# Other orders of the work for the first three and the last four images of a row-attention kernel

## What was changed

The uniform steps now run from 1 to 30. What the steps before them did for images 0 to 2, and what those behind them did for the last images, is written out, with an order of its own on each engine. Three dummy matmuls (`keep_busy`) stand where six did. Image 30's `P` is placed by DMA; image 31's by VectorE still. Products `o` of images 29 and 31 go to `xT_ps`'s banks. For image 31, GpSimd and VectorE each make one half of `resT`, ScalarE and VectorE each copy one half out, and each half has its own store.

```diff
--- before.py
+++ after.py
@@ -64,8 +64,11 @@
     return 0 <= n < IMAGES
-STEPS = range(-3, IMAGES + 5)
+LAST = IMAGES - 1
+STEPS = range(1, LAST)
 def row_attention_kernel(nc, x, wq, bq, wk, bk, wv, bv, out):
@@ -170,10 +173,17 @@
             sem("prob_ready"), sem("Phi_ready"), sem("Plo_ready"), sem("PT_ready"))
         o_ready, u_ready, resT_ready = sem("o_ready"), sem("u_ready"), sem("resT_ready")
         rps_ready, res_ready = sem("rps_ready"), sem("res_ready")
+        last_resT_ready, last_res_ready = sem("last_resT_ready"), sem("last_res_ready")
+        def o_bank(n, h):
+            if real(n + 3) or n == LAST - 1:
+                return to_ps[h][:]
+            return xT_ps[:, h * 512:(h + 1) * 512]
         def placed_by_dma(n):
-            return n < IMAGES - 2
+            return n < LAST
         block = ctx.enter_context(nc.Block())
@@ -210,13 +220,22 @@
             sp.wait_ge(w_loaded, 16 * 5)
             for n in range(1, XB):
                 load(n)
+            load(XB)
             for i in STEPS:
                 place(i - 1)
                 store(i - 5)
-                if i >= 0:
-                    load(i + XB)
+                load(i + XB)
+            store(LAST - 5)
+            place(LAST - 1)
+            for n in range(LAST - 4, LAST):
+                store(n)
+            for h, semaphore in ((0, res_ready), (1, last_res_ready)):
+                sp.wait_ge(semaphore, done(LAST, 2, 0) if h == 0 else 1)
+                sp.dma_start(out_v[LAST][:, h * HALF:(h + 1) * HALF],
+                             res[:, LAST % RB, tiles(h)].rearrange("p j c -> p (j c)")).then_inc(stored[LAST % RB], 16)
             for n in range(RB):
-                sp.wait_ge(stored[n], 16 * len(range(n, IMAGES, RB)))
+                sp.wait_ge(stored[n], 16 * (len(range(n, IMAGES, RB)) + (n == LAST % RB)))
         @block.gpsimd
         def _(pool):
@@ -313,6 +332,28 @@
                                         o_scale[:], mean_var[:, n % XB, 0:1], ALU.mult,
                                         ALU.add).then_inc(resT_ready, 1)
+            rstd(0)
+            shift(0)
+            x_low(0, 0)
+            x_low(0, 1)
+            rstd(1)
+            shift(1)
+            std(0)
+            o_shifted(0)
+            x_low(1, 0)
+            rstd(2)
+            shift(2)
+            x_low(1, 1)
+            std(1)
+            o_shifted(1)
+            std(2)
+            sum_scaled(0)
+            probabilities(0)
+            x_low(2, 0)
+            rstd(3)
+            o_shifted(2)
+            shift(3)
+            x_low(2, 1)
             for i in STEPS:
                 std(i + 2)
                 p_low(i - 1)
@@ -325,6 +366,16 @@
                 o_shifted(i + 2)
                 shift(i + 3)
                 x_low(i + 2, 1)
+            p_low(LAST - 1)
+            sum_scaled(LAST)
+            probabilities(LAST)
+            result(LAST - 3, 0)
+            p_low(LAST)
+            result(LAST - 3, 1)
+            for n in range(LAST - 2, LAST):
+                result(n, 0)
+                result(n, 1)
+            result(LAST, 0)
         @block.scalar
         def _(act):
@@ -406,6 +457,19 @@
                 nc.scalar.copy(res[:, n % RB, tiles(h)].rearrange("p j c -> p (j c)"),
                                vr_ps[h][:]).then_inc(res_ready, 1)
+            x_out(0)
+            x_high(0, 0)
+            x_high(0, 1)
+            x_out(1)
+            t_out(0, 0)
+            t_out(0, 1)
+            x_high(1, 0)
+            x_high(1, 1)
+            v_high(0, 0)
+            v_high(0, 1)
+            exponent(0)
+            x_out(2)
+            t_out(1, 0)
             for i in STEPS:
                 t_out(i, 1)
                 x_high(i + 1, 0)
@@ -418,6 +482,19 @@
                 exponent(i)
                 t_out(i + 1, 0)
                 result_out(i - 4, 0)
+            t_out(LAST, 1)
+            result_out(LAST - 5, 1)
+            v_high(LAST, 0)
+            p_high(LAST - 1)
+            exponent(LAST)
+            v_high(LAST, 1)
+            result_out(LAST - 4, 0)
+            p_high(LAST)
+            result_out(LAST - 4, 1)
+            for n in range(LAST - 3, LAST):
+                result_out(n, 0)
+                result_out(n, 1)
+            result_out(LAST, 0)
         @block.tensor
         def _(pe):
@@ -522,12 +599,14 @@
                 if real(n + 3):
                     pe.wait_ge(t_ready, done(n + 3, 2, h))
+                elif n == LAST - 2:
+                    pe.wait_ge(xT_used, done(LAST))
                 else:
-                    pe.wait_ge(u_ready, done(n - 1, 2, h))
+                    pe.wait_ge(u_ready, done(n - 2, 2, h))
                 pairs = probT[:, n % PB].bitcast(F16).rearrange("p n (w e) -> p n w e", e=2)
                 for k in range(HT):
                     tile = h * HT + k
-                    to = to_ps[h][:, k * P:(k + 1) * P]
+                    to = o_bank(n, h)[:, k * P:(k + 1) * P]
                     nc.tensor.matmul(to, V_hi[:, n % VB, tile, :], pairs[:, tile, :, 0], start=True, stop=False)
                     nc.tensor.matmul(to, V_hi[:, n % VB, tile, :], pairs[:, tile, :, 1], start=False, stop=False)
                     mm = nc.tensor.matmul(to, V_lo[:, n % VB, tile, :], pairs[:, tile, :, 0], start=False, stop=True)
@@ -536,7 +615,11 @@
             def transpose_out(n, h):
                 if not real(n):
                     return
-                pe.wait_ge(resT_ready, done(n, 2))
+                if n < LAST:
+                    pe.wait_ge(resT_ready, done(n, 2))
+                else:
+                    pe.wait_ge(resT_ready, done(n, 2, 0))
+                    pe.wait_ge(last_resT_ready, 1)
                 if real(n + 4):
                     pe.wait_ge(Vlo_ready, done(n + 4, 2, h))
@@ -547,16 +630,31 @@
                     mm = nc.tensor.transpose(vr_ps[h][:, k * C:(k + 1) * C], resT[:, n % UB, j * P:(j + 1) * P], ident[:])
                 mm.then_inc(rps_ready, 1)
+            transpose_in(0, 0)
+            transpose_in(0, 1)
+            prepare()
+            statistics(0)
+            measure()
+            keep_busy(3)
+            transpose_in(1, 0)
+            transpose_in(1, 1)
+            t_product(0, 0)
+            statistics(1)
+            t_product(0, 1)
+            v_product(0, 0)
+            v_product(0, 1)
+            transpose_in(2, 0)
+            transpose_in(2, 1)
+            scores(0)
+            statistics(2)
+            t_product(1, 0)
+            t_product(1, 1)
+            transpose_in(3, 0)
             for i in STEPS:
                 transpose_in(i + 2, 1)
-                if i == -2:
-                    prepare()
                 o_product(i - 3, 0)
                 v_product(i, 0)
                 statistics(i + 2)
-                if i == -2:
-                    measure()
-                    keep_busy(6)
                 o_product(i - 3, 1)
                 v_product(i, 1)
                 scores(i)
@@ -565,6 +663,26 @@
                 t_product(i + 1, 1)
                 transpose_in(i + 3, 0)
                 transpose_out(i - 4, 1)
+            v_product(LAST, 0)
+            scores(LAST)
+            o_product(LAST - 3, 0)
+            v_product(LAST, 1)
+            o_product(LAST - 3, 1)
+            transpose_out(LAST - 4, 0)
+            transpose_out(LAST - 4, 1)
+            o_product(LAST - 2, 0)
+            o_product(LAST - 2, 1)
+            transpose_out(LAST - 3, 0)
+            transpose_out(LAST - 3, 1)
+            o_product(LAST - 1, 0)
+            o_product(LAST - 1, 1)
+            transpose_out(LAST - 2, 0)
+            transpose_out(LAST - 2, 1)
+            o_product(LAST, 0)
+            o_product(LAST, 1)
+            for n in (LAST - 1, LAST):
+                transpose_out(n, 0)
+                transpose_out(n, 1)
         @block.vector
         def _(dve):
@@ -704,10 +822,50 @@
                 dve.wait_ge(oshift_done, done(n))
                 wait(dve, resT_ready, done(n - UB, 2, h))
-                nc.vector.scalar_tensor_tensor(u[:, n % UB, half(h)], to_ps[h][:],
+                nc.vector.scalar_tensor_tensor(u[:, n % UB, half(h)], o_bank(n, h),
                                                o_shift[:, n % XB:n % XB + 1], X[:, n % XB, half(h)],
                                                ALU.add, ALU.mult).then_inc(u_ready, 1)
+            def last_result():
+                by_row = resT[:, LAST % UB].rearrange("p (j h q) -> p h j q", h=ROWS, j=TILES)
+                dve.wait_ge(u_ready, done(LAST, 2))
+                dve.wait_ge(rps_ready, done(LAST - UB, 2))
+                nc.vector.tensor_scalar(by_row[:, ROWS // 2:],
+                                        u[:, LAST % UB, half(1)].rearrange("p (h j q) -> p h j q", j=TILES, h=ROWS // 2),
+                                        o_scale[:], mean_var[:, LAST % XB, 0:1], ALU.mult,
```

(52 more changed lines are left out.)

## The program it belongs to

```python
B, H, W, C = (32, 32, 32, 128)
...
    xn = _gn(x)                      # per image and group of 4 channels: (g - mean) / sqrt(var + eps)
    q = jnp.einsum('bhwc,cf->bhwf', xn, wq) + bq
    k = jnp.einsum('bhwc,cf->bhwf', xn, wk) + bk
    v = jnp.einsum('bhwc,cf->bhwf', xn, wv) + bv
    attn = jnp.einsum('bhwc,bhvc->bhwv', k, q)
    attn = jax.nn.softmax(attn, axis=-1)
    out = jnp.einsum('bhwv,bhvc->bhwc', attn, v)
    return x + out * xn
```

## The kernel as it stood

| | before |
| --- | --- |
| time, median of 3 | 251.52 us (250.83 to 251.6) |
| the profiled execution's own time | 250.38 us |
| its span | 248.6 us |
| busy: PE / DVE / ACT / POOL | 93% / 84% / 83% / 87% |
| PE busy from 60 to 200 us | 138.20 of 140 us |
| PE busy from 15 to 20, 20 to 25 us | 3.14, 3.43 of 5 us |
| PE busy from 230 to 235, 235 to 240, 240 to 245, 245 to 249 us | 3.96, 4.22, 3.75 of 5 us, 0.00 of 4 us |
| granted TensorE clock, 10 to 15 us / all other windows looked at | 0.66 / 0.99 to 1.00 |
| `spread` product of images 1 and 2 on DVE (L622) | 0.21 us, 1.00 us |
| first product into `to_ps` of image 31 (L531) | 240.27 us |
| `resT` on POOL (L311), 128 x 512, mean | 784 ns |
| last `res` copy on ACT (L406) ends / span ends | 245.5 / 248.6 us |

### Its profile

How to read it: one execution, slowest core, us unless ns; L and a number is a source line. 1 busy time by engine, 2 the same in 40 slices (tenths; PEclk the granted TensorE clock), 3 DMA queues, 4 the chain that set the end, 5 groups by cost and what they waited for, 6 DMA issues and landing times.

```text
span 248.6 us, 11122 instructions
## 1 busy us (share of the span) xinstructions
PE 230.5 (93%) x4375; PEld 194.9 (78%) x4375; DVE 207.7 (84%) x473; ACT 206.3 (83%) x355; POOL 215.4 (87%) x364
## 2 busy tenths in 40 slices
PE   8757889999999999999999999999999999999782
PEld 4335668788888888788988888887898888888672
DVE  1737789998899899888999999998899999987890
ACT  2427998798999999889999999998989999998533
POOL 7155788999999999998999999999889999999572
PEclk9899999999999999999999999999999999999999
DMA  3840014333556654545566646464556554333564
GB/s 116 320 187 3 4 21 112 109 105 102 186 187 189 191 148 151 172 142 182 185 192 190 190 145 188 137 191 138 186 183 190 179 176 136 108 111 108 165 256 196
DMA packets 42627, 38.40 MB, mean 154 GB/s; under 512 B 34000, under 2 KB 34384, under 8 KB 42576
## 3 DMA queue, kind: packets, MB, share of 16 engines
q1 hardware_dynamic: 41856, 37.50, 47.8%
q10 hardware_dynamic: 720, 0.20, 0.3%
HBM read 16.97 MB, written 16.78 MB: 136 GB/s over the span
## 4 chain that ended last, share of the span: by engine, by line
PE 79%; DVE 7%; POOL 4%; issue 4%; DMA 3%; SPq 1%; ACT 1%; ACTq 0%; DVEq 0%; POOLq 0%
PE xT_ps L455 10%; PE vr_ps L547 10%; PE s_ps L510 8%; PE to_ps L477 6%; PE to_ps L531 5%; PE to_ps L480 5%; PE to_ps L533 5%; PE to_ps L532 5%; PE vr_ps L497 5%; PE vr_ps L499 5%; PE vr_ps L498 5%; PE to_ps L478 5%; DVE records L616 3%; PE stat_ps L463 3%; DMA probT<-packed 3%
## 5 line engine op out<-in xcount | busy, mean ns | idle before, releaser
L277 POOL TENSOR_TENSOR X_lo<-X,X_hi 128x512 f16<-128x512 f32 x64 | 74.2, 1159 | 1.7 <-ACT X_hi L361 1.7
L616 DVE BATCH_NORM_STATS2 records<-xT_ps 128x6 f32<-128x512 f32 x64 | 44.3, 695 | 17.4 <-PE xT_ps L455 15.2
L311 POOL TENSOR_SCALAR resT<-u,o_scale,mean_var 128x512 f32<-128x512 f32 x64 | 50.1, 784 | 4.5 <-DVE u L707 1.8
L381 ACT ACTIVATE V_hi<-vr_ps 128x512 f16<-128x512 f32 x64 | 38.9, 608 | 13.9 <-PE vr_ps L499 13.6
L372 ACT ACTIVATE t<-to_ps,h_col,t_scale 128x512 f32<-128x512 f32 x64 | 49.2, 777 | 0.0
L707 DVE SCALAR_TENSOR_TENSOR u<-to_ps,o_shift,X 128x512 f32<-128x512 f32 x64 | 46.6, 732 | 2.7 <-PE to_ps L533 1.6
L531 PE MATMUL to_ps<-probT,V_hi 128*128 128x128 f16 x256 | 46.7, 219 | 0.9 <-DMA probT<-packed 0.4
L533 PE MATMUL to_ps<-probT,V_lo 128*128 128x128 f16 x256 | 46.5, 218 | 0.0
L532 PE MATMUL to_ps<-probT,V_hi 128*128 128x128 f16 x256 | 46.5, 218 | 0.0
L499 PE MATMUL vr_ps<-w_hi,X_lo 128*128 128x128 f16 x256 | 46.2, 219 | 0.0
L498 PE MATMUL vr_ps<-w_lo,X_hi 128*128 128x128 f16 x256 | 46.1, 219 | 0.0
(11 more groups left out here) (78 smaller groups left out, 492.8 us busy)
## 6 DMA issues: line engine op xcount, KB each, us to landing
x_tok<-in_x SPq DMA_DIRECT2D x32, 512.0 KB, 4.2
out_x<-res SPq DMA_DIRECT2D x32, 512.0 KB, 3.1
probT<-packed SPq DMA_DIRECT2D x120, 32.0 KB, 2.2
w_in<-in_L_conv_wq ACTq DMA_DIRECT2D x1, 64.0 KB, 3.7
w_in<-in_L_conv_wk ACTq DMA_DIRECT2D x1, 64.0 KB, 3.5
w_in<-in_L_conv_wv ACTq DMA_DIRECT2D x1, 64.0 KB, 2.9
b_in<-in_L_conv_bk ACTq DMA_DIRECT2D x1, 0.5 KB, 3.2
b_in<-in_L_conv_bv ACTq DMA_DIRECT2D x1, 0.5 KB, 2.8
```

Of the source, the lines that this page charges most:

```text
L277: nc.gpsimd.tensor_tensor(X_lo[:, n % HB, half(h)], X[:, n % XB, half(h)], X_hi[:, n % HB, half(h)], ALU.subtract).then_inc(Xlo_ready, 1)
L311: nc.gpsimd.tensor_scalar(by_row[:, rows], u[:, n % UB, half(h)].rearrange("p (h j q) -> p h j q", j=TILES, h=ROWS // 2), o_scale[:], mean ...
L616: nc.vector.bn_stats(records[:, n % XB, 6 * h:6 * h + 6], xT_ps[:, half(h)]).then_inc(bn_done, 1)
```

## On the chip

New time over old: 1.0094, so slower.

| | before | after |
| --- | --- | --- |
| median of 20 runs each, taken in turn | 250.94 us | 253.3 us |
| ratio of the runs, 95% interval | | 1.0094 (1.007 to 1.0118) |
| profiled execution, its span | 250.38, 248.6 us | 253.19, 251.4 us |
| image 0 normalised (start of `x_out`) | 9.90 us | 10.03 us |
| image 1 normalised | 17.23 us | 17.95 us |

The change makes the kernel 0.9% slower. The last four rows split the 2.8 us between the two traces: 0.86 us by image 4, another 1.15 us (2.01 - 0.86) up to image 31, where both kernels have the same lists, and 0.8 us in the end (2.8 - 2.0). The ratios leave out executions more than 1.5% above the fastest of their kernel.

A forecast was written before the change was run, and what follows sets the result against it. TensorE was taken as full in the middle, so only its start and the tail could change: 251.5 - 1.4 (later steps start sooner) + 0.1 = 250.2 us, range 248.5 to 251.5.

The forecast's parts named there:

- Image 1's moments follow VectorE's weight scaling, about 0.9 us sooner: Start: with three dummy products, VectorE's weight scaling (last at 12.29 + 0.35 us) sets image 1's moments, about 0.9 us sooner.
- The moments wait behind six dummy products, 2.74 us; three fewer free them: Start: image 1's moments start at 13.54 us, after its transposes, which wait behind six dummy products taking 2.74 us.
- Image 2 gains 0.4 us more, since its `spread` need not meet `X_lo`: Start: image 2 gains 0.4 us more because its spread avoids X_lo, 1.00 against 0.21 us.
- Scores of image 31 come 1.7 us sooner, its transpose 0.9 us sooner: Tail: scores skip the wait for image 28's products, 1.7 us sooner than 231.51; transpose moves from 237.70 to about 236.8.
- The products of image 31 wait behind image 29's transposes, 1 us later than before: Tail: TensorE's order puts image 29's transposes first, so image 31's products start near 241.3 us, against 240.3 before.
- Halving image 31's last passes gives back about 1 us: Tail: splitting image 31's last passes over two engines and two stores gives back about 1 us.
- The end as a whole: about 0, uncertain by 1 us: Tail: its gains and losses together come to about 0, uncertain by 1 us.
- The rival named beforehand: Tail: image 31 waits on image 29's transposes and stores share DMA engines; loses 2 us, 252.1 us; slower given 0.08.
- The sum started from 251.5 us: Whole kernel: the forecast sum took 251.5 us as its starting time, less 1.4, plus 0.1.

## Afterwards

### Why the prediction was wrong

The measured outcome is a kernel 0.9% slower (253.3 against 250.94 us, ratio 1.0094, 1.007 to 1.0118), where 250.2 us was forecast. The main cause is the start. With the written-out start alone the kernel took 253.29 us against 250.4; with the written-out end alone 251.33. The part of it that the traces show is a collision. In the start, GpSimd's two `X_lo` passes of image 0 were moved ahead of a small operation that had held them back, and now lie over VectorE's two scalings of the value weights, which took 1.10 and 1.15 us instead of 0.28 and 0.35. They end 1.75 us later, and image 1's moments, through which its scale and everything behind it must go, wait for them. With 8 images, in executions where both kernels had begun image 1's transposes by 10.8 us, this made the moments 1.75 us late, out of 1.96 us at image 1 and 2.6 us of the time.

- *Image 1's moments follow VectorE's weight scaling, about 0.9 us sooner.* This is the step that failed. The engine and the place were right (the moments did start right behind `w_lo`), but the scalings' durations were carried over from the kernel before, where GpSimd's first `X_lo` pass began at 12.46 us, 0.17 us after the second scaling had. The moments started at 14.31 us instead of the forecast 12.6, and instead of 13.54 before. With the passes held back again the scalings took 0.28 and 0.35 us and the moments started at 12.59 us. The forecast had used the same effect one image later (a `spread` of 1.00 against 0.21 us) and had not looked for it here.
  The Trainium skill, "SBUF — State Buffer", "Who interferes with whom", says that a VectorE instruction with two SBUF inputs contends with a GpSimd instruction that reads SBUF, and that `tensor_scalar` can contend in its two-port modes; one of the two then blocks for the other's whole instruction. The trace agrees: `w_hi` ended at 13.21 us and `w_lo` at 14.39 us, each just after a GpSimd pass (about 13.1 and 14.24). Of instructions with at most one SBUF input outside those modes it says that they do not contend, and this agrees too: with the passes held back they lay over image 1's moments, which read from PSUM, and these took 1.28 us for two, as without them. The multiplication behind them, of two SBUF inputs, took 0.95 us instead of 0.21.
- *The moments wait behind six dummy products, 2.74 us; three fewer free them.* That was one execution's case and not the kernel's. In it the half clock lay on the dummies. In an 8-image execution of the kernel before, the same six took 1.47 us and image 1 was normalised at 15.65 instead of 17.23 us. With 32 images, the 26 executions of the kernel before with a mean clock of 0.980 to 0.988 have a median of 249.84 us, the 26 at 0.990 to 0.993 one of 251.0 us. If these are the same two cases, which no 32-image trace shows, about half of the executions had the gain that was to be won already, and the change takes it from them: the changed kernel stands at 253.3 and 253.2 us in the two groups. Against the better case the new start is over 2 us slower (2.26 us at image 4 with 8 images), against the case of the profile read 0.86 us.
- *Image 2 gains 0.4 us more, since its `spread` need not meet `X_lo`.* Wrong: it met such a pass again (21.07 to 22.22 us) and took 0.99 us.
- *Scores of image 31 come 1.7 us sooner, its transpose 0.9 us sooner.* Right in kind. Less the 2.0 us inherited, the scores were read 1.2 us sooner, the transpose came 0.3 us sooner. Missed was ScalarE's wait of 1.40 us for image 28's products, which the new order puts behind image 31's scores, for a `V_hi` buffer; `p_high`, `exponent` and VectorE's `v_low` stand behind it.
- *The products of image 31 wait behind image 29's transposes, 1 us later than before.* The mechanism was right and the term too small: image 31's products started at 243.84 us against 240.41, 1.4 us later net, and its first gate came later by as much. With those products put first the gates came 1.8 us sooner, but the last copy only 0.6 us sooner, as the transposes of three images then queued for ScalarE's copies out of two banks.
- *Halving image 31's last passes gives back about 1 us.* It gave 0.6 us: from the end of its last gate to the end of the span 5.3 us (251.4 - 246.15) against 5.9 us (248.6 - 242.72).
- *The end as a whole: about 0, uncertain by 1 us.* The end cost 0.8 us in the trace and, alone, a ratio of 1.0031 (1.0 to 1.0062). The rival named beforehand, 252.1 us by the end's order and stores, had the right side and the wrong half of the kernel.
- *The sum started from 251.5 us*, a median of three executions; 20 gave 250.94. The change was forecast at -1.3 us and measured at +2.4 us.

What stays open is what the changed kernel lost between images 4 and 31, with unchanged lists: 1.15 us of its trace's 2.8. The trace of before (250.38 us) is itself one of the quicker ones of its clock group (251.0), and every other 32-image trace lost time there against it. But the two with the uniform start lost 0.6 us each, and the five with the written-out start 0.9 to 2.1 us, so that the start seems to cost something there too, by a way that no run shows. The losses were TensorE's stands without a semaphore at nearly fixed places of its list, 1.7 us in before and up to 3.7 in the others, and waits for image 0's placement (0.95 us in the changed trace, and 1.12 us with the uniform start and the new end). Three instructions more at the start of TensorE's list did not shorten the stands.

Holding the two GpSimd passes back brought image 4 to 35.17 us, ahead of the 35.27 us of the kernel before, but nothing that could be told in the time (1.0107, 1.0064 to 1.015). So the collision is shown in the trace, and the start as a whole in the time. That removing the collision alone would restore the time is not shown, and how much of the 2.4 us it makes up stays open.

### What to carry to other kernels

When an operation is moved earlier on one engine, look for what the other engines do in that stretch, and for GpSimd and VectorE ask which of VectorE's instructions there take both operands from SBUF; their durations are not constants. A tiny operation that waits ahead of a long one may be what holds two engines apart. Before a gain is read from one trace, compare the clock of that stretch with other executions: the wait to be removed may exist only in some of them. Count from the first image that is ready, too: here that moment lay between 9.21 and 10.18 us in traces with the very same start.

### What the runs showed of the hardware

- The same six dummy products took 2.74 us in one execution and 1.47 us in another of the same start, as the granted clock was at its lower level (1.2 GHz) over them or not; in the second it was at its lower level later, over 15 to 20 us (0.50), after TensorE had been busy for 3.18 of the 5 us from 10 to 15. A lower mean clock went with a shorter time (249.84 against 251.0 us); that this comes from what the low stretch falls on is an inference.
- With five dummy products at the very start instead of eight, the same six later dummies took 2.7 us and two weight products 0.80 us instead of 0.49, while the windows showed a granted clock of 1.00. So durations of equal products say more than that column.
- VectorE's 128 x 128 scalings beside a GpSimd pass took 1.10 and 1.15 us instead of 0.28 and 0.35 us, and a 128 x 48 multiplication 0.95 to 1.00 instead of 0.21 us. A scaling that had begun 0.17 us before the pass took 0.35 us all the same.
- TensorE stood for 0.3 to 1.0 us without a semaphore at four or five of matmuls 1696, 1818, 1941, 3049, 3171 and 3294, counted through the trace, in each of eight traces with different starts and ends. Within each three the places are about 123 matmuls apart, and 16,384-byte packets of the profile's queue of kind "instruction" come about once an image (6 to 7 us), so supply of instructions is a likely reason. That was argued from the traces and not tried further.
